# Attention scores from float32 operands on quarters of TensorE's rows, and a shorter FP4 rounding, in a two-layer decoder

**Trace summary.** One profiled execution on the slowest core, in us unless ns is written; L12 is line 12 of the kernel. 1 busy time (PEld: TensorE's weight loads), 2 busy tenths in 40 slices (PEclk: granted clock), 3 DMA queues, 4 the chain that ended last, 5 costly groups with the idle time before them and its releaser, 6 DMA issues.

```text
span 189.9 us, 3373 instructions; the slowest of 8 cores (183.9 to 189.9 us)
## 1 busy us (share of the span) xinstructions
PE 146.7 (77%) x1080; PEld 107.3 (56%) x1080; DVE 141.3 (74%) x450; ACT 107.1 (56%) x280; POOL 77.6 (41%) x119
## 2 busy tenths in 40 slices
PE   0046899985976999999999999978764468765483
PEld 0035687673653567677776878757553235344372
DVE  3548879675796796985436607749999998999991
ACT  5465287687520057776795779999870263322211
POOL 8658518679020000001213402241633757788610
PEclk9999999999696699999999999999978586999969
DMA  5998004569779100000000000000000000000003
GB/s 71 205 224 290 0 0 156 116 165 299 190 181 240 23 7 12 5 7 3 0 3 0 2 0 3 0 0 2 0 3 0 0 0 0 2 0 0 0 3 112
DMA packets 14498, 11.04 MB, mean 58 GB/s; under 512 B 1616, under 2 KB 13680, under 8 KB 14480
## 3 DMA queue, kind: packets, MB, share of 16 engines
q1 hardware_dynamic: 14480, 10.82, 22.1%
HBM read 6.95 MB, written 3.74 MB: 56 GB/s over the span
## 4 chain that ended last, share of the span: by engine, by line
PE 41%; DVE 35%; DMA 8%; ACT 4%; POOL 4%; issue 4%; SPq 3%; DVEq 0%
DMA x<-in_x 5%; PE bank L662 4%; PE bank L643 4%; PE bank L707 4%; PE bank L647 4%; PE bank L622 4%; DVE nm L1002 4%; DVE wide L1077 3%; PE bank L626 3%; DVE n_st L255 3%; DMA q<-s_q 3%; POOL n_rs L271 2%; DVE q L323 2%; DVE k L333 2%; DVE q L329 2%
## 5 line engine op out<-in xcount | busy, mean ns | idle before, releaser
L271 POOL TENSOR_TENSOR n_rs<-n_ve,neg_half 128x2 f32<-128x2 f32 x28 | 20.1, 725 | 64.0 <-DVE n_ve L266 61.3
L1002 DVE TENSOR_REDUCE nm<-bank 128x4 f32<-128x480 f32 x32 | 19.9, 653 | 7.5 <-PE bank L626 6.5
L281 ACT ACTIVATE xn<-x,n_nb,n_rs 128x128 f32<-128x128 f32 x40 | 17.5, 489 | 12.4 <-DVE n_nb L275 12.4
L1325 ACT ACTIVATE probs<-bank 120x512 f32<-120x512 f32 x32 | 17.6, 600 | 8.4 <-PE bank L647 8.4
L622 PE MATMUL bank<-pen,identb 128*128 128x480 bf16 x32 | 14.3, 448 | 4.4 <-DVE nm L1002 2.8
L824 PE MATMUL bank<-guT,xT 128*128 128x352 f32 x32 | 13.3, 571 | 3.7 <-ACT xT L1237 3.7
L255 DVE BATCH_NORM_STATS2 n_st<-x 128x6 f32<-128x128 f32 x48 | 11.5, 281 | 5.1 <-DMA x<-in_x 4.8
L626 PE MATMUL bank<-k,q 96*128 96x240 bf16 x64 | 14.4, 314 | 0.0
L1237 ACT COPY xT<-bank 128x256 f32<-128x256 f32 x24 | 8.8, 376 | 7.7 <-PE bank L503 7.7
L958 DVE TENSOR_TENSOR x<-bank,x 128x256 f32<-128x256 f32 x12 | 5.1, 422 | 10.0 <-PE bank L512 6.3
L647 PE MATMUL bank<-q,k 100*128 100x128 bf16 x128 | 12.4, 218 | 0.0
(11 more groups left out here) (226 smaller groups left out, 434.9 us busy)
## 6 DMA issues: line engine op xcount, KB each, us to landing
k<-s_k SPq DMA_DIRECT2D x8, 192.0 KB
q<-s_q SPq DMA_DIRECT2D x4, 384.0 KB, 5.0
s_k<-k SPq DMA_DIRECT2D x2, 384.0 KB, 3.5
s_q<-q SPq DMA_DIRECT2D x4, 192.0 KB, 4.1
all_late<-in_all_late SPq DMA_DIRECT2D x1, 755.0 KB, 11.4
all_rows<-in_all_rows SPq DMA_DIRECT2D x1, 576.0 KB, 9.6
x<-in_x SPq DMA_DIRECT2D x4, 128.0 KB, 5.6
ctx<-in_ctxT SPq DMA_DIRECT2D x1, 512.0 KB, 10.8
```

The source lines that it names most:

```text
L271: pool.tensor_tensor(self.rs[:, g, :], self.ve[:, g, :], self.half[:], ALU.pow).then_inc(self.rstd_ready, 1)
L281: last = act.activation(out[:, b, :], x[:, b, :], ACT.Identity, bias=self.nb[:, g, b:b + 1], scale=self.rs[:, g, b:b + 1])
L1002: dve.tensor_reduce(nm[:, g, b, :, 2 * i:2 * i + 2].rearrange("p j s -> p s j"), banks.of["peak", u][:, 0:4 * LC].rearrange("p (s j k) -> ...
L1325: act.activation(probs[:, j % 2, 4 * i:4 * i + 4, :].rearrange("p h q -> p (h q)"), banks.of["score", u][0:LC, :], ACT.Exp, scale=float(HD ...
```

**Timings so far.**

| what | value |
|---|---|
| time, median of 3 runs | 190.32 us (189.07 to 192.29) |
| span of the profiled execution, slowest core | 189.9 us |
| spans of the 8 cores | 183.9 to 189.9 us |
| busy: PE, DVE, ACT, POOL | 146.7, 141.3, 107.1, 77.6 us |
| granted TensorE clock, mean of that core | 0.928 |
| first and last `peaks` matmul start | 46.1 and 74.4 us |
| first and last `scores` matmul start | 69.3 and 95.0 us |
| first and last query tile finished by DVE | 35.5 and 52.1 us |

**Reference program.**

```python
x = x + _L0_attn_ref(ln(x), ...)       # long convolution by FFT, gated
x = x + _L0_xattn_ref(ln(x), ctx, ctx, mask, ...)
x = x + _L0_ffn_ref(ln(x), ...)        # low-rank FFN with gelu
x = x + _L1_attn_ref(ln(x), W, b)      # softmax(f f^T + distance) f
x = x + _L1_xattn_ref(ln(x), ctx, ...) # linear attention with elu + 1
x = x + _L1_ffn_ref(ln(x), w_gate, w_up, w_down)
```

```python
def _L0_xattn_ref(q, k, v, mask, ...):           # NH = 16 heads of HD = 8
    Q, K, V = heads(q @ w_q.T + b_q), heads(k @ w_k.T + b_k), heads(v @ w_v.T + b_v)
    scores = einsum('bhqd,bhkd->bhqk', Q, K) / sqrt(HD)
    scores = where(mask == 0, -1e9, scores)      # 128 queries, 120 keys
    out = einsum('bhqk,bhkd->bhqd', softmax(scores), V)
    return merged(out) @ w_o.T + b_o

def fp4_quant_dequant(x):                        # blocks of 16 along the last dim
    scale = maximum(max(abs(xb)) / 6.0, 1e-12)
    xn = xb / scale
    idx = searchsorted([0.25, 0.75, 1.25, 1.75, 2.5, 3.5, 5.0], abs(xn))
    return [0, .5, 1, 1.5, 2, 3, 4, 6][idx] * sign(xn) * scale

def _L1_ffn_ref(x, w_gate, w_up, w_down):        # 128 -> 352 -> 128
    xq = fp4_quant_dequant(x)
    h = silu(xq @ fp4(w_gate).T) * (xq @ fp4(w_up).T)
    return fp4_quant_dequant(h) @ fp4(w_down).T
```

**Patch.** Scores. `peaks` multiplies the float32 queries of four heads (32 rows, features of four heads) by `k_own`, a copy of the keys for each of the four heads in which only that head's 8 rows are kept; one matmul with 32 rows and 480 columns makes four heads at once, and the four matmuls of a sequence stand on the four row quarters of the array, each with a bank of its own. `scores` is the same with `kT` and a masked copy of the queries `q_own`, 512 columns. The masked copies are made by ScalarE (16 of them) and VectorE (8). The mask and the negated maxima enter by one bfloat16 matmul with `select` over `bias_pen`, four rooms that VectorE fills with the mask; the maxima get there by two DMAs a sequence within SBUF. The bfloat16 parts, the DRAM round trips and the zeroing of `k6` are gone.

FP4. ScalarE squares the scaled value into a bfloat16 (`squaring`); the rounding constant is that plus a fixed one, added and subtracted by one VectorE instruction each. `binades` and `magics` are gone; GpSimd takes no more differences; h's sum is put into a PSUM bank of the gate matmul. The weights' FP4 steps are split over ScalarE, VectorE and GpSimd instead of VectorE alone. The orders of all engines are new.

```diff
     def peaks(g, b):
+        outs = [banks.take(pe, "peak", U * j + i, (maxed, U * j + i + 1)) for i in range(U)]
...
-        if b == 0 and i == 0:
-            pe.wait_ge(q_placed, 16 * (g + 1))
-            pe.wait_ge(k_placed, 48 * (g + 1))
-        pe.matmul(out[:, 0:4 * LC]..., identb[:], pen[:]..., start=True, stop=False)
-        for t in range(2):
-            last = pe.matmul(out[:, 2 * t * LC:2 * (t + 1) * LC]...,
-                             q6[0:PR, g, pair, b * L:(b + 1) * L], k6[0:PR, g, pair, :, b * P:b * P + LC], ...)
+        for out in outs:
+            pe.matmul(out[:, 0:HPG * LC]..., identb, pen[:]..., start=True, stop=False)
+        for i, out in enumerate(outs):
+            at = slice(i * RG, (i + 1) * RG)
+            pe.matmul(out[:, 0:HPG * LC]..., one[at, g, b * L:(b + 1) * L],
+                      k_own[at, :, j * P:j * P + LC], start=False, stop=True,
+                      tile_position=(i * RG, 0)).then_inc(ranked, 1)
...
     def scores(g, b):
-        pe.matmul(out[:]..., identb[:], penT[:]..., start=True, stop=False)
-        for h in range(4 * i, 4 * i + 4):
-            last = pe.matmul(out[:, at:at + P], k6[0:NR, g, h // 2, h % 2, b * P:(b + 1) * P],
-                             q6[0:NR, g, h // 2, b * L:(b + 1) * L], start=False, stop=(h % 4 == 3))
+        pe.wait_ge(n_placed[j], 32)
+        for i, out in enumerate(outs):
+            pe.matmul(out[:], select, bias_pen[:, j % ROOMS, HPG * i:HPG * (i + 1), :]..., start=True, stop=False)
+        for i, out in enumerate(outs):
+            at = slice(i * RG, (i + 1) * RG)
+            pe.matmul(out[:]..., kT[at, j * P:(j + 1) * P],
+                      q_own[at, g % 2, :, b * L:(b + 1) * L], start=False, stop=True,
+                      tile_position=(i * RG, 0)).then_inc(scored, 1)
...
+    def pen_room(r):
+        dve.tensor_copy(bias_pen[:, r], penT[:].unsqueeze(1).broadcast_to([P, NH, P])).then_inc(pen_spread, 1)
+    def query_own(g, h):            # on ScalarE for groups 0 and 1, on VectorE for 2 and 3
+        act.activation(q_own[:, g % 2, h], one[:, g], ACT.Copy, scale=w["own_head"][:, h:h + 1])
+    def key_own(i, h):
+        act.activation(k_own[:, h, i * H2:(i + 1) * H2], kT[:, i * H2:(i + 1) * H2], ACT.Copy,
+                       scale=w["own_head"][:, h:h + 1]).then_inc(k_ready[i], 1)
...
-    def store_queries(g, n): ...
-    def place_queries(g): ...
-    def store_keys(i, n): ...
-    def place_keys(g): ...
+    def place_shifts(g, b):
+        for t in range(2):
+            row = b * 2 * NH + t * NH
+            sp.dma_start(bias_pen[LC + t:LC + t + 1, j % ROOMS], nT[row:row + NH, g]).then_inc(n_placed[j], 16)
...
-    def binades(self, dve, i, a, m):
-        dve.mark(dve.eng.tensor_scalar(m.bitcast(I32), a.bitcast(I32), 0x7F800000, None, ALU.bitwise_and), ...)
-    def magics(self, dve, i, m):
-        dve.mark(dve.eng.tensor_scalar(m, m, 1.0, MAGIC, ALU.max, ALU.mult), ...)
-    def adding(self, dve, i, a, m):
-        dve.mark(dve.eng.scalar_tensor_tensor(a, a, BELOW, m, ALU.mult, ALU.add), ...)
-    def taking(self, pool, i, a, m, dve):
-        pool.tensor_tensor(a, a, m, ALU.subtract).then_inc(self.rounded, 1)
+    def squaring(self, act, i, a, m):
+        act.activation(m, a, ACT.Square, scale=SQUARED).then_inc(self.squared, 1)
+    def adding(self, dve, i, a, m, t):
+        dve.mark(dve.eng.scalar_tensor_tensor(t, m, STEP0, a, ALU.add, ALU.add), ...)
+    def taking(self, dve, i, a, m, t):
+        dve.eng.scalar_tensor_tensor(a, m, STEP0, t, ALU.add, ALU.subtract).then_inc(self.rounded, 1)
...
     def h_adding(g, b):
-        qh.adding(own, j, h_a(j), h_m(j))
+        qh.adding(own, j, h_a(j), h_m(j), banks.of[("gu", 0), j][:, 0:IN])
...
 ORDER = {
     "tensor": """
...
-        peaks.102@6 peaks.103@2 peaks.110@1 peaks.111@3 peaks.112@5 peaks.113@0 turn_shifts.0@6 peaks.200@2
+        finals.3@5 peaks.10@3472 turn_shifts.0@6 values.0@0 peaks.11@1563 turn1.2@4 values.1@7 queries.2@2
+        scores.00@1405 peaks.20@7632 values.2@1 weigh.00@4 turn_shifts.1@0 scores.01@5716 peaks.21@3024
```

More of the change, by code:

```diff
@@ L32 @@
 PAIRS = NH // 2
-TERMS = 6
-PR = 2 * HD * TERMS
+HPG = 4
+U = NH // HPG
+RG = HPG * HD
+ROOMS = 4
 NS = 64
@@ L41 @@
 PHASES = 8
-LATE_TAKEN, LATE_UNSCALED = 4, 6
+LATE_UNSCALED = 6
 NEG = -float(2 ** 30)
 EPS = 1e-5
-MAGIC = 1.5 * 2 ** 22
-BELOW = 1.0 - 2.0 ** -24
+STEP0 = 85.0 * 2 ** 16
+SQUARED = math.sqrt(2.0 ** 22 / 6)
+SIXTH = (1.0 + 2.0 ** -23) / 6
 def run(engine, stages, banks=None):
@@ L61 @@
     "tensor": """
[L62 to L66, removed]
@@ L72 @@
[L72 to L76, removed]
@@ L77 @@
[L77 to L91, removed]
@@ new lines @@
+        taps_sum@0 turn0.0@1 taps_spectrum@2 spectra.0@3 spectra.1@4 turn0.1@5 gates.0@6 inverse.0@7 mixes.0@0
+        gates.1@2 inverse.1@1 finals.0@3 keys.0@6 spectra.2@5 turn0.2@4 pen_turn@7 mixes.1@0 rank_product@3
+        keys.1@2 any_rows@1 inverse.2@6 gates.2@5 turn1.0@0 finals.1@7 mixes.2@4 queries.0@6 spectra.3@5
+        finals.2@0 turn0.3@3 peaks.00@1476 inverse.3@3 peaks.01@5201 mixes.3@3 turn1.1@4 gates.3@7 queries.1@6
+        finals.3@5 peaks.10@3472 turn_shifts.0@6 values.0@0 peaks.11@1563 turn1.2@4 values.1@7 queries.2@2
@@ new lines @@
+        scores.00@1405 peaks.20@7632 values.2@1 weigh.00@4 turn_shifts.1@0 scores.01@5716 peaks.21@3024
+        turn1.3@5 turn_raw.00@7 weigh.01@1 scores.10@6350 turn_shifts.2@2 turn_on.00@1 queries.3@4 values.3@7
+        turn_raw.01@6 peaks.30@1342 scores.11@7650 turn_on.01@1 kv_rows.0@3 peaks.31@4712 weigh.10@6 weigh.11@5
+        turn_raw.10@0 project.0@3 turn_raw.11@4 scores.20@7615 turn_on.10@2 turn_shifts.3@0 scores.21@4320
+        weigh.20@7 scores.30@6154 weigh.21@3 scores.31@7206 turn_on.11@1 kv_sums.0@5 turn_raw.20@4 turn_raw.21@3
@@ L175 @@
[L175 to L177 removed]
+        load_ranks load_late load_gu_high load_gu_low place_parts place_shifts.00 place_shifts.01
+        place_shifts.10 place_shifts.11 place_shifts.20 place_shifts.21 place_shifts.30 place_shifts.31 store.0
+        store.1 store.2 store.3""",
@@ L235 @@
 EARLY = [(n, P) for n in ("wkT", "icos", "isin", "ssT", "finT", "wqT", "wvT")]
-EARLY += [(n, 1) for n in ("bk", "ss_b", "bq")]
+EARLY += [(n, 1) for n in ("bk", "ss_b", "bq")] + [("own_head", HPG), ("identb", P // 2), ("select", P // 2)]
 LATE = [(n, P) for n in ("woT", "aWT", "xWqT", "xWkT", "xWvT", "xWoT", "dist", "V2")]
@@ L326, in magics @@
-    def magics(self, dve, i, m):
-        dve.eng.wait_ge(*dve.done(self.name, "binades", i))
-        dve.mark(dve.eng.tensor_scalar(m, m, 1.0, MAGIC, ALU.max, ALU.mult), self.name, "magics", i)
-    def adding(self, dve, i, a, m):
-        dve.eng.wait_ge(*dve.done(self.name, "magics", i))
-        dve.mark(dve.eng.scalar_tensor_tensor(a, a, BELOW, m, ALU.mult, ALU.add), self.name, "added", i)
-    def taking(self, pool, i, a, m, dve):
-        pool.wait_ge(*dve.done(self.name, "added", i))
-        pool.tensor_tensor(a, a, m, ALU.subtract).then_inc(self.rounded, 1)
@@ L374, in decoder @@
     ident = w["ident"]
-    identb = sb("identb", [P, P], BF16)
+    identb, select = (w[n].bitcast(BF16) for n in ("identb", "select"))
     half = sb("neg_half", [P, GB])
@@ L433, in decoder @@
     qx, qh = Quant("qx", sem, sb, G, GB * NB), Quant("qh", sem, sb, B, NBH)
-    w_am, w_sc, w_rs = (sb("w_" + n, [P, 4 * NB]) for n in ("am", "sc", "rs"))
-    w_a, w_m = sb("w_a", [P, 4 * P]), sb("w_m", [P, 4 * P])
+    qw = Quant("qw", sem, sb, 3, 4 * NB)
+    w_a, w_m = sb("w_a", [P, 3, 4 * P]), sb("w_m", [P, 3, 4 * P], BF16)
     n0, n1, n2, n3, n4, n4b, n5 = (Norm(n, sem, norm_room) for n in ("n0", "n1", "n2", "n3", "n4", "n4b", "n5"))
@@ L444, in decoder @@
                         "ctx_loaded out_stored")
-    k_stored, k_placed, q_stored, q_placed, n_stored, n_placed, parts_placed = sems(
-        "k_stored k_placed q_stored q_placed n_stored n_placed parts_placed")
+    n_placed = [sem(f"n_placed{j}") for j in range(B)]
+    parts_placed = sem("parts_placed")
     half_set, weights_made, decayed, cosine, states_ready, taps_made, taps_ready, spec_made, spec_ready = sems(
@@ L455, in decoder @@
         "masks_ready any_made any_ready pen_turned penT_ready")
-    k_made, kT_ready, k_high, k_left, k_mid, k_low, ones_ready = sems(
-        "k_made kT_ready k_high k_left k_mid k_low ones_ready")
-    k_zeroed = [sem(f"k_zeroed{g}") for g in range(G)]
-    xT1_ready, qT_ready, q_high, q_left, q_mid, q_low = sems("xT1_ready qT_ready q_high q_left q_mid q_low")
+    k_made, kT_ready, pen_spread = sems("k_made kT_ready pen_spread")
+    xT1_ready, qT_ready = sems("xT1_ready qT_ready")
+    k_ready, q_ready = [sem(f"k_ready{i}") for i in range(2)], [sem(f"q_ready{g}") for g in range(G)]
     ranked, maxed, shifts_ready, n_turned, nT_ready = sems("ranked maxed shifts_ready n_turned nT_ready")
@@ L483, in decoder @@
               (gu_low[:].rearrange("p c k -> p (c k)"), KC[2], 2 * D), (w["wd"], P, IN)]
```

(165 more changed lines are left out.)

385 lines of the change are left out of this document (150 added, 235 removed).

**Effect.** Run time went down by 11.5%.

The changed kernel takes 168.72 us (median of 4 runs, 168.5 to 168.82); the kernel before took 191.03 us beside it. The ratio is 0.885, 95% interval 0.880 to 0.891. An execution can fall into a slower state of the chip, and the ratios here compare only fast ones, so they can differ a little from the ratio of the two medians.

What follows compares the result with a forecast made beforehand. It took TensorE's score matmuls and their late start to bind from 46 to 100 us, and VectorE from about 128 us. Sum: 190.3 - 7 (scores) - 6 (FP4) - 1 (start) = 176.3 us, range 169 to 184.

Steps and rivals of the forecast that it cites:

- scores: Score matmuls from 46 to 100 us: at most 10 us back without DRAM trips, less added costs; net gain about 7 us.
- FP4: Rounding of x and h on VectorE, which ends the kernel: 6.8 us less work, counted as 6 us for added hops.
- start: Start of the kernel: lighter start-up work gives another 1 us.
- The row quarters overlap: Peaks and scores matmuls: if row quarters overlap like column quarters, a sequence pays about 0.95 us for peaks, 1.0 for scores.
- the cost on TensorE: Float32 peaks and scores against bfloat16 products at 0.83 and 0.90 us a sequence: 2 us more in all.
- the gain ahead of them that the forecast looked for: Before 46 us: first peaks matmul waits for a 5.15 us DRAM load; 2 us of idle there counted as recoverable.
- 4.6 us of half clock in the peaks stretch: TensorE from 46 to 65 us: granted clock of 0.84 and 0.52 costs about 1.5 and 3.1 us, mostly expected back.
- The forecast's rival: Float32 row quarters do not overlap: 43 us more on TensorE, about 220 us; slower by over 2% got 0.05.
- The columns' quarters in the weighing matmuls: Weighing, 16 matmuls of 128 columns on four column quarters: 1.01 us instead of 3.8, the model for row quarters.
- the 5 to 10 us that were allowed for them: VectorE's mask copies and masked queries: some 5 to 10 us added, partly in idle time, so charged 1 us.

**Why the prediction was right in direction and too small by over a third.**

The forecast was 176.3 us, made of three gains (scores 7 us, FP4 6 us, start 1 us), with a range of 169 to 184. Measured were 168.72 us against 191.03: 22.3 us off, where 14 were forecast, and 0.3 us below the low end of the range. Undoing the parts in the changed kernel gives their sizes:

| part | forecast | measured | by |
|---|---|---|---|
| FP4 rounding of x and h | 6 us | 9.7 us (10.5 when done alone in the kernel before) | changed kernel with the old rounding of x and h: 178.41 us |
| order of the start | 1 us | 9.4 us | changed kernel with the old start: 178.14 us |
| scores, weights, orders between | 7 us | 3.3 us | changed kernel with both undone: 187.77 us, ratio 0.983 to the kernel before |

The total hides that the errors in part cancel: the scores were put 3.7 us too high, the start 8.4 and the FP4 part 3.7 us too low. That the total missed by no more is luck.

**Main cause.** Two things of about the same size make the result: VectorE no longer takes exponent bits and makes constants for the FP4 rounding of x and h (9.7 us), and no engine waits at the start for loads that its next stage doesn't need (9.4 us). The float32 scores without DRAM trips, with the weights' rounding and the orders in between, give 3.3 us by themselves. The 9.4 us of the start were measured with the new scores in place. In the kernel before, with its bfloat16 parts and DRAM trips, a start joined from the new order made it 4 us slower; that the new scores are what lets the early start through is argued from this and not shown, as no start fitted to the kernel before was run.

**The start was the step that failed.** The forecast put 1 us for "lighter start-up work". The table of the kernel before showed first peaks at 46.1 us. Its chain held a 9.52 us load of x (start us, us, what), and VectorE had the statistics of all four groups and the masks in its queue ahead of the first spectral product at 18.99 us:

```profile
4.38 9.52 DMA x<-in_x
```

```profile
18.99 1.28 DVE L976 TENSOR_TENSOR wide<-bank,spectrum 128x512 f32<-128x512 f32 x2
```

In the changed kernel that product starts at 13.27 us. With the old start put back VectorE stood waiting for the load of x until 14.23 us and for the mask until 16.88 us, with the product at 19.64 us, and the first peaks matmul came 8.4 us later in the median of the cores. The delay then passes to the end in full. From first peaks to the first gate-up matmul the changed kernel takes 105.1 us in the median core and with the old start 105.4: in the slowest core TensorE is busy for 87.6 of the 90 us from 30 to 120 us, and VectorE for 14.40 of the 14.5 us behind that. The last stretch is 1.1 us longer with the old start (32.3 against 31.2 us), which stays open. The spread fits too: the cores' spans lie within 1.3 us (165.4 to 166.7) with the new start, 4.4 us (173.0 to 177.4) with the old one, and the metric is the slowest core.

**FP4: the mechanism was right, the size low.** Taken off were exponent bits and constants, about 11 us of VectorE's work, and given back two kinds of subtraction, about 4 us; the forecast was 6 to 7. VectorE's busy time fell by 11.1 us between the kernel with the old rounding and the changed one (136.4 to 125.3). Most of the missed 4 us are in instructions that nobody changed or that were priced as before: the eight scale instructions of h fell from 3.8 to 1.7 us, and the eight subtractions took 3.8 us in all where four had taken 2.5 us alone. The traces show why the scale instructions fell. With the old rounding four of the eight took 0.75 to 0.90 us instead of 0.16 to 0.17, and each of the four started under a running GpSimd instruction and ended 0.03 to 0.04 us after it; with the new rounding two were held, at 0.25 and 0.47 us. GpSimd's seven subtractions in that stretch, 3.9 and 2.4 us, are gone; one of the four held instructions stood behind such a subtraction, the others behind products that GpSimd still makes, at other moments. How much of the rest of the missed time is such waiting too was not isolated. The Trainium skill, GPSIMD Engine Reference, section 1 "Specifications", has GpSimd's SBUF interfaces shared with VectorE, with contention for VectorE instructions in a two-port mode or with two SBUF inputs. That the two engines contend agrees with the 0.90 and 0.17 us of the same instruction; its mode is not in the profile.

**Scores: what was right and what not.** The row quarters overlap: four float32 matmuls with 32 rows and 480 columns take 1.02 us, against 0.95 forecast, and with 512 columns 1.07 against 1.0. The Trainium skill, TensorE: Matmul & The Clock Gate, section "Measured speedup vs the span model", has 3.07 times for four such tiles of 512 columns; here it is 3.5 times (4 x 0.89 / 1.02) for float32 with 480, where 0.89 us is an estimate for one of them from the 1.90 us of four 256-column float32 matmuls in the kernel before. The term that was mis-sized is the cost on TensorE. Before, a bank's mask matmul (L622, L643) and its products (L626, L647) took, in peaks and in scores, four times a sequence:

```profile
68.88 0.21 PE bank L622
69.08 0.21 PE bank L626 x2
69.29 0.22 PE bank L643
69.51 0.23 PE bank L647 x4
```

The forecast priced only the products. The four mask matmuls of a sequence now take 0.92 us for peaks and 0.97 for scores, each about 0.1 us more than before, and with the products a sequence costs 1.94 us for peaks and 2.04 for scores against 1.6 and 1.8: about 4.5 us more over 8 sequences instead of the 2 forecast. The whole balance is read from the changed kernel with the old start and the old rounding against the kernel before, in the median core of each. First peaks come 8.6 us earlier (44.8 to 36.2 us), which is the gain ahead of them that the forecast looked for. From there to the first gate-up matmul it takes 5.8 us longer (101.6 to 107.4), of which 4.5 are the matmuls just told and the rest is open. 8.6 - 5.8 leaves 2.8 us, near the 3.3 measured.

**A reading that misled.** The forecast counted 4.6 us of half clock in the peaks stretch as time to win back. That was the slowest core of one execution, with a granted clock of 0.79 from 46 to 70 us; four of the other cores in the same execution had 1.00 there, two 0.93 and one 0.86. For most cores there was little to win back.

**The strongest case against it did not happen.** The forecast's rival was that row quarters do not overlap in float32, with some 220 us. Had they not, TensorE would have had over 40 us more. The columns' quarters in the weighing matmuls (16 in 1.01 us) were the right row to price them by.

**Left open:** how the 3.3 us divide between the float32 scores, the weights' rounding spread over three engines and the orders in between; none of these was run alone.

**What to carry to other kernels.**

Read the waits of the first 20 us with the same care as the crowded stretch: an in-order engine that asks for a load ahead of work that doesn't need it delays everything behind, and a kernel that is busy to its end hands that on in full. A transfer's price belongs to an order: one DRAM trip of the queries cost 27 us in an order that puts consumers right behind producers, while in the kernel before TensorE waited for its loads 1.4 to 3.9 us in all. When VectorE ends the kernel, taking work off it and off GpSimd together can be worth more than the sum of the instructions says (9.7 us where the sum said 6.8), because VectorE's short instructions can stand waiting for GpSimd's; look for one instruction with two durations before you price it by its mean. And look at all cores before counting a low clock as time to be had.

**What the runs showed of the hardware.**

- A store to DRAM and a load back for each group, 128 KB each, kept TensorE waiting 17.8 us over four groups, and its busy time in the stretch rose by 8.2 us (36.98 to 45.16) at a granted clock of 0.84: the cost of a wait was about half as much again in the matmuls behind it.
- A VectorE instruction on 128x22 float32 values took 0.16 to 0.17 us, and 0.75 to 0.90 us when it started under a GpSimd instruction on 128x352 values; it then ended 0.03 to 0.04 us after that one (kernel with the old rounding put back).
- Four float32 matmuls on the four row quarters, 32 rows each, took 1.02 us with 480 columns and 1.07 us with 512.
- A copy of 128x2048 bfloat16 values with a repeated source took VectorE 0.69 us. The four mask rooms took 2.7 us and the eight masked queries 2.5 us, together the low end of the 5 to 10 us that were allowed for them:

```profile
L914 DVE COPY bias_pen<-penT x4: 685/687/689, 25.1 to 27.0; 128x2048 bf16<-128x2048 bf16 x4
```
